# Second PSUM banks for projections, and feed-forward operands transposed by DMA

## The diff under test

K with V and the queries get a second bank each: even units use half of `b_up` and `b_pt`, odd ones `b_kv` and `b_q`. Where the one bank also kept small results of ScalarE and GpSimd apart from those of the next unit, waits are added. In the feed-forward, from tile 2 on for x and for all tiles but the last for h, the transposes on TensorE and the copies on ScalarE are replaced by DMA transposes from SBUF to SBUF. The subtraction that makes h integer moves from VectorE to GpSimd for tiles 1 to 5. Gate-up chunks go through three pairs of banks. TensorE makes all four chunks of a tile ahead of the down product, VectorE takes each result a step later, and the hardware loops over tiles are written out.

```diff
+H_ON_DVE = (0, TILES - 2, TILES - 1)
...
+        b_kvs, b_qs = (b_up[:, 1, :], b_kv), (b_pt, b_q)
+        b_pairs = ((b_kv, b_up[:, 0, :]), (b_q, b_up[:, 1, :]), (b_pt, b_s))
...
+        def pair(t, c):
+
+            return b_pairs[c % 2 if t == 0 else (4 * (t - 1) + c) % len(b_pairs)]
+
+        def used_by(t, c):
+
+            k = 4 * t + c
+            return 0 if k == 6 else k - 1 if k < 6 else k - 2
...
+            def turn_x(t):
+                sp.wait_ge(x_int_done, t + 1)
+                sp.wait_ge(gu_mm, 4 * (t - 1))
+                sp.dma_start_transpose(xqt[:, t % 2, :, :], xq[:, t % 2, :]).then_inc(xqt_in[t % 2], 16)
+
+            def turn_h(t):
+                if t in H_ON_DVE:
+                    sp.wait_ge(h_int_done, H_ON_DVE.index(t) + 1)
+                else:
+                    sp.wait_ge(h_pool_done, t)
+                need(sp, d_mm, t - 1)
+                sp.dma_start_transpose(hqt[:, t % 2, :, :], hq[:, t % 2, :]).then_inc(hqt_in[t % 2], 16)
+
+            for t in range(1, TILES + 3):
+                if t + 1 < TILES:
+                    turn_x(t + 1)
+                if t == 1:
+                    sp.wait_ge(pad_done, 1)
+                if t < TILES:
+                    turn_h(t - 1)
+                if t >= 3:
+                    store(t - 3)
...
@@ gpsimd, q_power (k_power likewise) @@
+                need(pool, qn_done, n)
                 pool.tensor_tensor(q_r[:, :], q_v[:, :], half[:, :], ALU.pow).then_inc(q_r_done, 1)
...
+            def int_h(t, i):
+                pool.wait_ge(h_rounded, t + 1)
+                if t >= 2:
+                    pool.wait_ge(hqt_in[i], 16 * (t // 2))
+                pool.tensor_tensor(hq[:, i, 0:FF], hid[:, i, :], magic_col[:, :].to_broadcast([P, FF]), ALU.subtract).then_inc(h_pool_done, 1)
...
@@ scalar @@
             def squares_q(n):
                 act.wait_ge(q_mm, n + 1)
+                need(act, q_sum_done, n)
...
             def ff_step(t, i):
-                if not peeled or 2 <= t < TILES:
-                    copy_hqt(t - 2, i)
...
-                if not peeled or t + 1 < TILES:
-                    copy_xqt(t + 1, 1 - i)
...
@@ vector, gate_up: hid is free when GpSimd has read it @@
+                if c == 0:
+                    need(dve, h_pool_done, t - 2)
...
@@ vector, ff_step, as it is after @@
+                if t + 1 < TILES:
                     x_clip(t + 1, 1 - i)
+                if t + 2 < TILES:
+                    x_stats(t + 2, i)
+                if t + 1 < TILES:
+                    x_scale(t + 1, 1 - i)
+                if t + 2 < TILES:
+                    x_aggr(t + 2, i)
+                if t == 2:
+                    gate_up(t, i, 0)
+                if t < TILES:
                     h_max_of(t - 1, 1 - i)
                 elif t == TILES:
                     last_max(1)
+                if t <= TILES:
                     h_scale(t - 1, 1 - i)
+                if 2 < t < TILES:
                     gate_up(t, i, 0)
+                if t >= 3:
+                    result(t - 3, 1 - i)
+                if t + 1 < TILES:
                     int_x(t + 1, 1 - i)
+                if t < TILES:
                     gate_up(t, i, 1)
+                if t == TILES - 1:
+                    last_max(0)
+                if t < TILES and t - 1 in H_ON_DVE:
                     int_h(t - 1, 1 - i)
                 elif t == TILES:
                     last_int_h()
+                if t < TILES:
                     gate_up(t, i, 2)
+                if t + 2 < TILES:
                     x_max(t + 2, i)
+                if t < TILES:
                     gate_up(t, i, 3)
...
@@ tensor @@
             def kv_rows(n):
-                need(pe, v_lo_done, n)
+                need(pe, v_lo_done, n - 1)
...
-                        i = parts(b_kv[:, 2 * b * HD:2 * (b + 1) * HD],
+                        i = parts(b_kvs[n % 2][:, 2 * b * HD:2 * (b + 1) * HD],
...
             def queries(n):
-                need(pe, qn_done, n)
+                need(pe, qn_done, n - 1)
...
-                    i = parts(b_q[:, :], lat_cols(False, k, t), lat_cols(True, k, t),
+                    i = parts(b_qs[n % 2][:, :], lat_cols(False, k, t), lat_cols(True, k, t),
...
             def gate_up(t, i, c):
-                if c == 0:
+                if c == 0 and t < 2:
                     pe.wait_ge(xqt_done, t + 1)
-                if not (isinstance(t, int) and 4 * t + c < 2):
-                    pe.wait_ge(h_done, 4 * t + (c - 1))
+                elif c == 0:
+                    pe.wait_ge(xqt_in[i], 8 * t - 8 * i)
+                need(pe, h_done, used_by(t, c))
...
             def ff_step(t, i):
...
+                if t < TILES:
+                    for c in range(4):
+                        gate_up(t, i, c)
+                if t >= 2:
                     down(t - 2, i)
-                if not peeled or t < TILES:
-                    gate_up(t, i, 2)
-                if not peeled or t + 1 < TILES:
-                    transpose_x(t + 1, 1 - i)
-                if peeled and t == TILES - 1:
-                    transpose_h(t - 1, 1 - i)
-                if not peeled or t < TILES:
-                    gate_up(t, i, 3)
-                if not peeled or t < TILES - 1:
-                    transpose_h(t - 1, 1 - i)
-                if peeled and t == TILES:
+                if t == TILES:
                     last_transpose_h()
...
+            pe.wait_ge(qn_done, UNITS - 1)
             transpose_x(0, 0)
```

More of the change, by code:

```diff
@@ L80 @@
 EPS_ROOT = (HD * RMS_EPS) ** 0.5 / LIFT
+H_DEQS = (slice(10, 11), slice(13, 14))
 X_MAX, X_SCALE, X_INV, X_DEQ, X_DEQ_G, X_DEQ_U = slice(0, 1), slice(1, 2), slice(3, 4), slice(4, 6), slice(4, 5), slice(5, 6)
-H_MAX, H_SCALE, H_INV, H_DEQ, H_MAX_A, H_MAX_B = (slice(i, i + 1) for i in (6, 7, 9, 10, 11, 12))
+H_MAX, H_SCALE, H_INV, H_MAX_A, H_MAX_B = (slice(i, i + 1) for i in (6, 7, 9, 11, 12))
 def abs_in_unit(n):
@@ L190, in build @@
         xq = sb("xq", [P, 2, HID], BF16)
-        xqt = sb("xqt", [P, 2, HID], BF16)
+        xqt = sb("xqt", [P, 2, KC, P], BF16)
         gated = sb("gated", [P, 2, GUN], F32)
         hid = sb("hid", [P, 2, FF], F32)
-        hq = sb("hq", [P, 2, FF], BF16)
-        hqt = sb("hqt", [P, 2, FFC * P], BF16)
+        hq = sb("hq", [P, 2, FFC * P], BF16)
+        hqt = sb("hqt", [P, 2, FFC, P], BF16)
         res = sb("res", [P, 2, HID], F32)
@@ L258, in build @@
         b_up = es.enter_context(nc.psum_tensor("b_up", [P, 2, 512], F32))
-        b_fsum = b_up[:, 1, 0:3]
-        b_xqt, b_xqt_first = (b[:, 0:HID // 2].bitcast(BF16) for b in (b_s, b_pt))
+        b_kvs, b_qs = (b_up[:, 1, :], b_kv), (b_pt, b_q)
+        b_fsum = b_up[:, 0, TILES + 4:TILES + 7]
+        b_xqt = b_pt[:, 0:HID // 2].bitcast(BF16)
+        b_pairs = ((b_kv, b_up[:, 0, :]), (b_q, b_up[:, 1, :]), (b_pt, b_s))
         b_cstat = b_up[:, 0, 0:TILES]
-        b_wstat = b_pt[:, 0:4]
+        b_wstat = b_up[:, 0, TILES:TILES + 4]
         def sems(names):
@@ L307, in build @@
         d_mm, res_done = sems("d_mm res_done")
+        xqt_in, hqt_in = sems("xqt_in0 xqt_in1"), sems("hqt_in0 hqt_in1")
+        pad_done, h_pool_done = sems("pad_done h_pool_done")
         def need(eng, s, count):
@@ L460, in _, with store @@
             turn_p(UNITS - 1)
[L462 to L471, removed]
+            def store(t):
+                sp.wait_ge(res_done, t + 1)
+                sp.dma_start(out[t * P:(t + 1) * P, :], res[:, t % 2, :]).then_inc(out_done[t % 2], 16)
+            def turn_x(t):
[18 more added lines that the diff above has]
+                    store(t - 3)
             for i in range(2):
@@ L529, in k_power @@
                 pool.wait_ge(k_sum_done, n + 1)
+                need(pool, kn_done, 2 * n)
                 pool.tensor_tensor(k_r[:, :], k_v[:, :], half[:, 0:2], ALU.pow).then_inc(k_r_done, 1)
@@ L586, in _ @@
                     low_p(n - 2)
[L587 to L590, removed]
+            def int_h(t, i):
[3 more added lines that the diff above has]
+                pool.tensor_tensor(hq[:, i, 0:FF], hid[:, i, :], magic_col[:, :].to_broadcast([P, FF]), ALU.subtract).then_inc(h_pool_done, 1)
+            for t in range(2, 4):
+                x_power(t, t % 2)
+            for t in range(2, TILES):
+                if t + 2 < TILES:
+                    x_power(t + 2, t % 2)
+                if t < TILES - 1:
+                    int_h(t - 1, 1 - t % 2)
         @block.scalar
@@ L640, in squares_k_high_v @@
                 act.wait_ge(kv_mm, n + 1)
+                need(act, k_sum_done, n)
                 t = ORDER[n][1]
                 for b in range(2):
-                    i = act.activation(sq_junk[:, b, :], b_kv[:, 2 * b * HD:(2 * b + 1) * HD], ACT.Square,
+                    i = act.activation(sq_junk[:, b, :], b_kvs[n % 2][:, 2 * b * HD:(2 * b + 1) * HD], ACT.Square,
                                        scale=1.0 / LIFT, accum_out=k_ss[:, b:b + 1])
```

(164 more changed lines are left out.)

18 lines of the change are left out of this document (1 added, 17 removed).

## What the kernel has to compute

```python
x = x + xattn(layernorm(x), ctx)     # 32 heads of 128, 8 KV heads
x = x + ffn(layernorm(x))            # 512 -> 1376 -> 512

# xattn
kv = concatenate([context, latents], axis=1)
q, k, v = latents @ Wq, kv @ Wk, kv @ Wv
q, k = rms_norm(q, q_norm_w), rms_norm(k, k_norm_w)
out = softmax(q @ k.T / sqrt(128)) @ v @ Wo

# ffn; each bitlinear rounds the rows of its input to 8 bits by their
# largest magnitude, and its weights to -1, 0, 1 by their mean magnitude
out = bitlinear(silu(bitlinear(x, w_gate)) * bitlinear(x, w_up), w_down)
```

## The kernel as it stood

| what | value |
|---|---|
| time, median of 3 runs | 702.14 us (701.63 to 702.41) |
| the profiled execution: its own time, its span | 702.16 us, 700.4 us |
| busy over the span: PE, DVE, ACT, POOL | 672.2, 584.3, 499.2, 388.0 us |
| busy from 40 to 80 us (opening): PE, DVE, ACT, POOL | 33.21, 36.01, 28.99, 24.53 us |
| busy from 200 to 300 us (attention): PE, DVE, ACT, POOL | 100.00, 79.94, 72.51, 58.86 us |
| busy from 660 to 680 us (feed-forward): PE, DVE, ACT, POOL | 20.00, 18.00, 16.81, 3.43 us |

### Its profile

How to read it: one execution, slowest core, us unless ns; L and a number is a source line. 1 busy time by engine, 2 the same in 40 slices (tenths; PEclk the granted TensorE clock), 3 DMA queues, 4 the chain that set the end, 5 groups by cost and what they waited for, 6 DMA issues and landing times.

```text
span 700.4 us, 15171 instructions
## 1 busy us (share of the span) xinstructions
PE 672.2 (96%) x4843; PEld 438.2 (63%) x4843; DVE 584.3 (83%) x1359; ACT 499.2 (71%) x1868; POOL 388.0 (55%) x528
## 2 busy tenths in 40 slices
PE   7687999999999999999999999999999999989996
PEld 6464566666666666666666666666666666655663
DVE  6888898788868886888779988999899987878985
ACT  6677667677876787678767786578676665576884
POOL 1766766555655665566655665666656665631200
PEclk9999999999999999999999999999999999999999
DMA  8588568658775787568656776589755554420011
GB/s 277 135 191 150 111 124 177 119 111 167 175 140 115 143 195 152 112 141 187 124 110 129 173 168 125 107 176 180 139 103 105 114 113 76 76 52 11 32 44 46
DMA packets 200286, 89.73 MB, mean 128 GB/s; under 512 B 182672, under 2 KB 182800, under 8 KB 200208
## 3 DMA queue, kind: packets, MB, share of 16 engines
q1 hardware_dynamic: 200208, 88.78, 60.2%
HBM read 42.60 MB, written 2.10 MB: 64 GB/s over the span
## 4 chain that ended last, share of the span: by engine, by line
PE 83%; DVE 6%; POOL 4%; issue 3%; ACT 2%; DMA 1%; SPq 0%; DVEq 0%; POOLq 0%; ACTq 0%
PE b_o L1371 7%; PE b_o L1373 7%; PE b_o L1372 7%; PE b_kv L1371 7%; PE b_kv L1373 7%; PE b_kv L1372 7%; PE b_q L1371 7%; PE b_q L1373 7%; PE b_q L1372 7%; PE b_o L1550 2%; PE b_up L1517 2%; PE b_s L1371 2%; PE b_s L1373 2%; PE b_s L1372 2%; PE b_ot L1373 2%
## 5 line engine op out<-in xcount | busy, mean ns | idle before, releaser
L662 ACT ACTIVATE prob<-b_s,s_neg,wstat 128x128 f32<-128x128 f32 x256 | 113.7, 454 | 73.3 <-DVE s_neg L973 73.3
L1371 PE MATMUL b_kv<-ws,kvt 128*128 128x256 f16 x512 | 140.4, 274 | 2.7 <-DMA kvt<-xs 1.5
L1372 PE MATMUL b_kv<-ws,kvt 128*128 128x256 f16 x512 | 140.3, 274 | 0.0
L1373 PE MATMUL b_kv<-ws,kvt 128*128 128x256 f16 x512 | 140.3, 274 | 0.0
L1371 PE MATMUL b_q<-ws,kvt 128*128 128x512 f16 x256 | 97.8, 382 | 9.4 <-DVE qn L962 8.1
L1372 PE MATMUL b_q<-ws,kvt 128*128 128x512 f16 x256 | 97.7, 381 | 0.0
L1373 PE MATMUL b_q<-ws,kvt 128*128 128x512 f16 x256 | 97.5, 381 | 0.0
L1371 PE MATMUL b_o<-ws,ot 128*128 128x512 f16 x256 | 97.0, 379 | 0.2 <-DVE ot L998 0.2
L1372 PE MATMUL b_o<-ws,ot 128*128 128x512 f16 x256 | 97.0, 379 | 0.0
L1373 PE MATMUL b_o<-ws,ot 128*128 128x512 f16 x256 | 97.0, 379 | 0.0
L549 POOL TENSOR_TENSOR qs<-qn,qs 128x512 f16<-128x512 f32 x64 | 74.0, 1156 | 39.9 <-DVE qs L967 39.9
(11 more groups left out here) (173 smaller groups left out, 1758.2 us busy)
## 6 DMA issues: line engine op xcount, KB each, us to landing
f_raw<-w_ffn SPq DMA_DIRECT2D x48, 352.0 KB, 3.5
w_raw<-w_attn SPq DMA_DIRECT2D x32, 336.0 KB, 3.8
w_raw<-w_attn SPq DMA_DIRECT2D x16, 352.0 KB, 3.8
w_raw<-w_attn SPq DMA_DIRECT2D x16, 256.0 KB, 3.1
acc<-x SPq DMA_DIRECT2D x8, 256.0 KB, 3.5
ctx_raw<-ctx_t SPq DMA_DIRECT2D x8, 256.0 KB, 4.1
qt<-qs SPq DMA_TRANSPOSE x128, 2.7
y<-res SPq DMA_DIRECT2D x8, 256.0 KB, 2.0
```

The source lines that it names most:

```text
L662: e = act.activation(prob[:, i, :], b_s[:, i * P:(i + 1) * P], ACT.Exp, bias=s_neg[:, i:i + 1], scale=s_scale, accum_out=p_sum[:, i:i + 1])
L1371: pe.matmul(dst, hi, rhi, start=first, stop=False)
L1372: pe.matmul(dst, hi, rlo, start=False, stop=False)
L1373: return pe.matmul(dst, lo, rhi, start=False, stop=last)
```

## Forecast, written ahead of the run

The prediction took VectorE to pace the opening once the `qn` wait went, and TensorE to limit steady attention and the feed-forward. 4 + 5 + 1.5 - 3 = 7.5 us less gave 694.5 us, range 688.5 to 700.5.

## On the chip

Change in run time: -0.3%.

| | before | after |
|---|---|---|
| time, median | 702.12 us (14 runs) | 699.88 us (698.13 to 700.82, 14 runs) |
| ratio to before, 95% interval | | 0.997 (0.9958 to 0.9982) |
| span of the profiled execution | 700.4 us | 699.0 us |
| first read of queries by VectorE (`qn`), units 0 and 1 | 28.17, 36.37 us | 29.18, 37.39 us |
| the same, units 2 and 9 | 49.77, 119.19 us | 51.84, 121.28 us |

The kernel became 2.2 us faster, where 7.5 us were forecast. The two traces split it at the transposes of the second x: behind them the feed-forward gave 3.1 us, and they themselves, which stand among the last units of attention, came 1.7 us later, where the forecast had them 4 us earlier.

A forecast was written before the change was run, and what follows sets the result against it.

The forecast's parts named there:

- the second banks: Opening of attention: second banks for K with V and for queries were credited with 4 us less.
- TensorE's 8.1 us of waiting for `qn`: Opening: query matmuls wait 8.1 us for the read freeing the only query bank; claimed to go, half credited, 4 us.
- what would set the pace after the wait was gone: Opening, 40 to 80 us: VectorE, busy 36.01 us of those 40, was to set the pace.
- the transposes taken off TensorE: Feed-forward: DMA takes over the transposes of x and h, 0.84 us less in each of six steps, 5.0 us.
- the end: End of feed-forward: last gate-up runs ahead of a 2.38 us down product; 1.5 us remain after the order of results.
- waits on the longer ways of x and h: Feed-forward: 2 us before the first step turning x by DMA, 1 us for the way of h; 3 us lost.
- the first x turned by DMA: Feed-forward, before the first step that turns x by DMA: TensorE probably waits 2 us.
- the 3.1 scaled from 512 columns: Feed-forward: GpSimd's subtraction for h was to take 3.1 us for 1376 columns, from 1162 ns for 512.
- The way of h: Feed-forward: maximum, rounding, GpSimd, DMA take about 14 us; at 17 or more, 8.5 us steps and 706 us (slower: 0.08).

## Review

### Why the prediction missed its size

**The main cause: the forecast credited the second banks with 4 us in the opening, and they are worth nothing there or less.** Put alone on the kernel before, they made it slower, 703.32 us against 702.11 (ratio 1.0022, 1.0008 to 1.0035). Taken out of the changed kernel, they left 699.1 us against 699.88. So the whole gain of 2.2 us is the feed-forward's, 3.0 us by the kernel with one bank each, less what the banks took back: 0.8 us by that kernel, which is not clear of noise, and 1.2 us by the banks alone, which is.

**The step that failed** was to read TensorE's 8.1 us of waiting for `qn` (VectorE's read that frees the query bank) as time of which half, 4 us, comes off the kernel. The wait did vanish, and the query matmuls of unit 1 did start sooner (27.90 us, before 28.90). But TensorE then stood at the next thing in its order. Between the reads of the queries of unit 2 and unit 9 the kernel took 69.42 us before (119.19 - 49.77) and 69.44 us after (121.28 - 51.84), with 6.3 us of that wait in it and without. These are the two ends, before and then after:

```profile
49.77 0.68 DVE L962 TENSOR_TENSOR qn<-b_q,q_r 128x512 f32<-128x512 f32 x1
...
119.19 0.69 DVE L962 TENSOR_TENSOR qn<-b_q,q_r 128x512 f32<-128x512 f32 x1
```

```profile
51.84 0.67 DVE L986 TENSOR_TENSOR qn<-b_pt,q_r 128x512 f32<-128x512 f32 x1
...
121.28 0.69 DVE L986 TENSOR_TENSOR qn<-b_q,q_r 128x512 f32<-128x512 f32 x1 [0.18 <-POOL q_r L573]
```

What does move the opening is work of the other engines. With 5.64 us of VectorE's work on the weights gone (zeros stored in place of the low parts, which are left out), the way from the queries of unit 0 to those of unit 9 became 4.77 us shorter and the kernel took 695.14 us; with one bank and the same relief it took 695.41. The forecast had named VectorE as what would set the pace after the wait was gone, from its 36.01 busy us of 40. The opening was held by VectorE and the engines beside it already while the wait was there, and then none of the wait may be credited.

The chain of waits before had shown it. Of the 71 us between 22 and 93 us GpSimd has 25, VectorE 17, ScalarE 9 and TensorE 5 (fillers and K with V of unit 2); in the rest the engine that the chain is on waited for nothing that the profile shows. Around 84 us, where TensorE waited 1.32 us for `qn`, the chain is elsewhere (start us, us, what):

```profile
80.47 0.55 POOL q_v L537
81.09 1.57 POOL q_r L539
82.65 1.13 POOL xs L497
83.78 1.12 POOL ps L554
...
85.26 1.16 POOL qs L549
...
93.40 0.69 DVE qn L962
```

That VectorE alone sets the pace is not shown. GpSimd has the larger share of the chain, and the same relief of VectorE made two of GpSimd's steps quicker, by 2.7 us from unit 2 to unit 9 (14.0 to 11.3 us). No run relieved GpSimd alone.

**What the prediction did not have: idle time in one piece cost clock.** With one bank TensorE idled 1.86 us before the queries of unit 1 and 2.36 us before unit 2. With two it idled 4.39 us before unit 2, and then ran its fillers and most of K with V at 1.2 GHz (granted clock 0.50 from 35 to 40 us; 6.3 us from 35.09 to 41.39). That piece does lie on the path, since everything of unit 2 waits for it: unit 1 to unit 2 took 14.45 us, against 13.40 before. With the gap filled by matmuls of no use the clock stayed at 1.00, the stretch took 12.03 us, and the kernel 696.73 us. With one bank and the gap filled the stretch took 12.04 us and the kernel 697.07. So the slow clock cost 2.4 us here with two banks and 1.4 us in the kernel before, and the 1.0 us between them is what the banks lost at this place; with the clock held, no difference between one bank and two is left that the runs can show.

The page "TensorE: Matmul & The Clock Gate" of the Trainium skill, under "HAM oscillation — how this bites in real kernels", tells of another kernel in which idle gaps lowered the clock, and of its version with the loop reordered so that the clock holds, for which it says: "Adding PSUM double-buffering gave no further gain". The runs here agree: with the gap filled and the clock held, 697.07 us for one bank and 696.73 for two. The page "Perfetto Trace Analysis" of the Trainium skill, under "Matmuls", advises to rotate independent matmul groups through different banks; here that brought no gain, neither where TensorE was busy all the time (100.00 us in 100, before and after) nor in the opening, where the other engines set the pace.

**One microsecond more of the later end of attention** arose in unit 0 of the profiled execution: from 12.7 to 16.6 us the matmuls of K with V took 0.42 us each, where they took 0.27 before (the granted clock of that stretch reads 1.00 all the same), and `qn` of unit 0 came at 29.18 us in place of 28.17. The banks do not decide it alone: of the four profiled executions with two banks three had it (29.06 to 29.56 us) and one had not (28.34), and of the four with one bank one had it (29.12) and three had not (28.17 to 28.20). Whether two banks make it likelier is open.

**The feed-forward was right in its sum, less so in its parts.** Forecast: 5.0 us for the transposes taken off TensorE, 1.5 for the end, less 3 for waits on the longer ways of x and h, so 3.5 us less; the traces show 3.1 and the times 3.0.
- The transposes on TensorE: a step without a wait went from 7.91 to 7.05 us, as forecast (0.84). h lost its transposes in seven tiles, not six, so 6 x 0.22 + 7 x 0.62 = 5.7 us went.
- The end: the last gate-up chunk does run ahead of a down product of 2.38 us, as forecast, but from its start to the last down product it takes 9.16 us (684.04 to 693.20) where it took 7.05 (687.38 to 694.43). About 0.3 us remain of the 1.5 credited, since the down product of tile 6 waits 1.82 us for h turned by DMA, and the last transposes of h stand behind it in TensorE's order.
- The waits: 0.20 us for the first x turned by DMA, where 2 were forecast, and elsewhere 0.76, 0.86 and 1.05 us, where 1 was. Together 2.9 us against 3: the sum was right and the places were not. By these parts the feed-forward gives 5.7 + 0.3 - 2.9 = 3.1 us.
- GpSimd took 2.48 us for 1376 columns, less than the 3.1 scaled from 512 columns. The way of h, from the start of its maximum to its landing, took 10 and 11 us for two tiles (658.80 to 668.8, 665.94 to 677.0), where 14 were forecast, without a row to show it, and 17 feared, with steps of 8.5 us. The five steps from 647.6 to 685.2 us took about 7.5 us on average.

### What to carry to other kernels

A wait for a buffer is worth nothing if the engine that frees the buffer is itself held to the pace of the stage: compare the times of one recurring event (here the read of queries, unit by unit) and ask what else that event waits for before crediting any of the wait. The relief of an engine that the chain of waits runs through, even by leaving work out, tells in one run what a microsecond of it is worth; look then whether the instructions of its neighbours became shorter too, as GpSimd's did here. And look where removed waits will pile up: several short gaps made into one long one can lower TensorE's clock for the work behind it, and a few matmuls into a free bank kept it, for some 2.4 us of the 3.2 here.

### What the hardware showed

- After idle times of 4.37 to 4.41 us the granted clock was 0.50 or 0.51 over the window from 35 to 40 us, in all three profiled executions with two banks and no filler. After 2.36 us idle at the same place it was 0.66 and 0.69 of full over the window from 35 to 40 us in two executions with one bank, but 1.00 in a third: the same gap did not cost the same each time.
- Useless matmuls of 3.8 us, issued on TensorE while it had nothing else to do, made the whole kernel 3.2 us faster (699.88 to 696.73).
- GpSimd's power of 128x4 elements took 1.56 us while VectorE subtracted weights beside it (128x704, two operands in SBUF), and 1.00 us at the same place while VectorE stored zeros; its addition of 128x4 just ahead took 0.53 and 0.20 us. The starts of the instructions agree: the one behind the power began 1.53 and 0.98 us after it.
- GpSimd's subtraction of 1376 columns with a broadcast operand took 2.48 us (1.8 ns a column), that of 512 columns with two full operands 1.16 us (2.3 ns a column).
